# Three sign chunks made by GpSimd, and a variance product placed behind line products

### What does this kernel compute?

```python
# x: 16 x 224 x 224 x 32. _gn: normalized over H, W and pairs of channels.
x = x + shift(_gn(x))                 # layer 0: gather by an offset per image, zero outside
x = x + conv3x3(sign(_gn(x)), sum_m sign(W[m])) + bias                   # layer 1
x = x + relu(dct_fft_mix(_gn(x), R) + _gn(x) @ W.T + b)                  # layer 2
x = x + relu(dct_fft_mix(_gn(x), R) + _gn(x) @ W.T + b)                  # layer 3

sign(v) = where(v >= 0, 1, -1)
dct_fft_mix: DCT along one axis, FFT along the other, 32 x 32 modes kept,
             a channel mixing per mode, and back
```

### What does the change do?

Chunks 4, 5 and 6 of image 0's signs are made by GpSimd, after its gathers 4, 7 and 10 of image 1, each as one instruction of ten (or nine) lines. They have a semaphore of their own; those who wait for signs choose by chunk. VectorE's conv adds of units 7 to 12 wait for the chunk that reads their border line. Besides, TensorE issues the first spectrum's variance product before it turns a unit instead of behind it, and VectorE reads it before the conv add of that unit instead of behind it.

```diff
+        def wait_signs(engine, c):
+            if c in POOL_SIGNS:
+                engine.wait_ge(pool_sign_full, POOL_SIGNS.index(c) + 1)
+            else:
+                engine.wait_ge(sign_full, sum(a not in POOL_SIGNS for a in range(c + 1)))
...
             def load_edges(c):
-                sp.wait_ge(sign_full, c + 1)
+                wait_signs(sp, c)
...
+            def signs(c):                                     # on GpSimd
+                pool.wait_ge(main_full, 2 * (c - CSLOTS + 1))
+                rows = sign[c % CSLOTS].rearrange("p (l f) -> p l f", f=LW)
+                lo, hi = CHL * c - 1, min(CHL * c + CHL + 1, LINES)
+                if hi == LINES:
+                    nc.gpsimd.memset(rows[:, CHL + 1, 2:2 + SIZE], 1.0)
+                nc.gpsimd.tensor_scalar(
+                    rows[:, 0:hi - lo, 2:2 + SIZE],
+                    image[0][:, SIZE * lo:SIZE * hi].rearrange("p (l q) -> p l q", q=SIZE),
+                    m1[0][:], 2.0, ALU.is_ge, ALU.mult).then_inc(pool_sign_full, 1)
...
                 if j < UNITS:
                     gather(1, j)
+                if j in SIGNS_AFTER:
+                    signs(SIGNS_AFTER[j])
                 if j - MASK_LAG in POOL_MASKS:
                     mask_strip(j - MASK_LAG)
...
                 if n % 2 == 0:                                # TensorE, conv_line
-                    pe.wait_ge(sign_full, c + 1)
+                    wait_signs(pe, c)
...
                 if u == UNITS + 1:                            # VectorE, add
-                    dve.wait_ge(sign_full, CHUNKS + CSLOTS)
+                    wait_signs(dve, CHUNKS + CSLOTS - 1)
+                if ph == 0 and (n + 1) // 2 in POOL_SIGNS:
+                    wait_signs(dve, (n + 1) // 2)
...
+                    if u == UNITS + 3:
+                        take_var(use_spec(0, VAR))
                     add(ph, s)
...
                     if u == UNITS + 3:
-                        take_var(use_spec(0, VAR))
                         take_rows(0, 0)
...
-                    if s % 2 == 1 and s // 2 + CSLOTS < CHUNKS:
+                    if s % 2 == 1 and s // 2 + CSLOTS < CHUNKS and CHUNKS * ph + s // 2 + CSLOTS not in POOL_SIGNS:
                         signs(CHUNKS * ph + s // 2 + CSLOTS)
...
-UNIT_SLOTS = {UNITS + 2: ((), (), (MEAN,)), UNITS + 3: ((), (VAR,), (ROWS,)), UNITS + 4: ((), (), (ROWS + 1,)),
+UNIT_SLOTS = {UNITS + 2: ((), (), (MEAN,)), UNITS + 3: ((VAR,), (), (ROWS,)), UNITS + 4: ((), (), (ROWS + 1,)),
...
+SIGNS_AFTER = {4: 4, 7: 5, 10: 6}
+POOL_SIGNS = tuple(SIGNS_AFTER.values())
```

More of the change, by code:

```diff
@@ L236, in program @@
         shift_masked, shift_added = sem("shift_masked"), sem("shift_added")
-        sign_full = sem("sign_full")
+        sign_full, pool_sign_full = sem("sign_full"), sem("pool_sign_full")
         edge_full = [sem(f"edge_full{i}") for i in range(CSLOTS)]
```

### Where does the old version spend its time?

How to read it: one execution, slowest core, us unless ns; L and a number is a source line. 1 busy time by engine, 2 the same in 40 slices (tenths; PEclk the granted TensorE clock), 3 DMA queues, 4 the chain that set the end, 5 groups by cost and what they waited for, 6 DMA issues and landing times.

```text
span 418.4 us, 10121 instructions; the slowest of 8 cores (413.8 to 418.4 us)
## 1 busy us (share of the span) xinstructions
PE 335.8 (80%) x3688; PEld 202.9 (48%) x3688; DVE 265.5 (63%) x539; ACT 180.1 (43%) x360; POOL 80.8 (19%) x100
## 2 busy tenths in 40 slices
PE   0011002889899899999999999999999999999995
PEld 0011001445555545666556666665766664665443
DVE  2765678459997846747566346567345668467554
ACT  1009948249566627444556444547554432000000
POOL 9103720068720101321102114000200000200000
PEclk9999999799999989999999999999999999999999
DMA  7999996268813722987602737600810025682455
GB/s 197 330 323 331 301 321 206 46 185 244 229 52 70 246 75 81 296 278 228 202 1 63 244 101 199 207 1 2 246 60 2 2 90 188 200 327 119 175 219 222
DMA packets 20193, 72.27 MB, mean 173 GB/s; under 512 B 2736, under 2 KB 3376, under 8 KB 20144
## 3 DMA queue, kind: packets, MB, share of 16 engines
q0 software_dynamic: 10016, 41.16, 32.6%
q1 hardware_dynamic: 10128, 30.45, 21.5%
HBM read 55.49 MB, written 12.85 MB: 163 GB/s over the span
## 4 chain that ended last, share of the span: by engine, by line
PE 70%; DVE 13%; issue 7%; DMA 5%; SPq 2%; DVEq 1%; ACT 1%; POOL 0%; ACTq 0%; POOLq 0%
PE main L501 15%; PE turned L553 12%; PE main L467 8%; PE side L623 7%; PE vps L565 6%; PE main L516 5%; DMA image<-in_x 4%; PE main L482 3%; PE side L599 3%; PE side L606 3%; PE turned L501 3%; DVE image L978 2%; SPq L322 2%; DMA ring<-in_x,start 2%; DVE image L1042 1%
## 5 line engine op out<-in xcount | busy, mean ns | idle before, releaser
L745 ACT ACTIVATE tout<-turned 112x512 f32<-112x512 f32 x112 | 61.0, 595 | 109.2 <-PE turned L553 101.8
L501 PE MATMUL main<-image,wnorm 128*128 128x448 f32 x184 | 76.7, 552 | 0.9 <-DVE image L1051 0.6
L553 PE MATMUL turned<-slate,image 128*112 128x128 f32 x448 | 61.2, 280 | 4.4 <-DVE image L1042 4.1
L705 ACT ACTIVATE junk<-image,nk 128x896 bf16<-128x896 f32 x56 | 58.1, 1040 | 2.9 <-DVE image L1045 2.9
L553 PEld LDWEIGHTS turned<-slate,image 128*112 128x112 f32 x448 | 48.2, 135 | 20.8 <-issue 20.4
L401 POOL DMA_DIRECT2D ring<-in_R x44 | 23.8, 542 | 161.1 <-PE side L623 129.4
L501 PEld LDWEIGHTS main<-image,wnorm 128*128 128x128 f32 x184 | 32.9, 189 | 33.8 <-issue 33.7
L1045 DVE SCALAR_TENSOR_TENSOR image<-main,image 128x896 f32<-128x896 f32 x28 | 30.0, 1087 | 18.5 <-PE main L516 15.6
L1042 DVE SCALAR_TENSOR_TENSOR image<-main,cbias,image 128x896 f32<-128x896 f32 x28 | 32.0, 1143 | 14.4 <-PE main L488 8.7
L565 PE MATMUL vps<-tout,slate 112*32 112x128 f32 x896 | 36.0, 276 | 0.8 <-issue 0.7
L369 POOL DMA_INDIRECT ring<-in_x,start x19 | 22.3, 1175 | 59.9 <-DVE start L943 52.9
(11 more groups left out here) (188 smaller groups left out, 512.1 us busy)
## 6 DMA issues: line engine op xcount, KB each, us to landing
ring<-in_R POOLq DMA_DIRECT2D x44, 512.0 KB, 6.3
image<-in_x SPq DMA_DIRECT2D x28, 448.0 KB, 12.3
out<-image SPq DMA_DIRECT2D x26, 448.0 KB, 2.8
conv_in<-in_R POOLq DMA_DIRECT2D x8, 512.0 KB, 8.9
conv_in<-conv_in SPq DMA_DIRECT2D x20, 114.0 KB
rowspec<-in_R POOLq DMA_DIRECT2D x2, 512.0 KB, 6.5
shared<-shared SPq DMA_DIRECT2D x8, 114.0 KB
out<-image SPq DMA_DIRECT2D x4, 224.0 KB, 2.9
```

Of the source, the lines that this page charges most:

```text
L501: nc.tensor.matmul(banks[:, h, 0:PAIR], wnorm[b][:], image[b][:, first:first + PAIR], start=True, stop=False, skip_group_check=True)
L553: last = nc.tensor.transpose(turned[0:HALF, h, P * l:P * (l + 1)], image[b][:, first:first + HALF], con["k_ident"])
L705: nc.scalar.activation(junk[taken[0] % 2][:], view, func, accum_out=total, **scale_bias).then_inc(junk_done, 1)
L745: nc.scalar.activation(tout[u % TOUT][:, h, :], turned[0:HALF, h, :], ACT.Copy).then_inc(a_copied, 1)
```

### What were the times without the change?

| | |
|---|---|
| time, median of 3 runs | 418.55 us (418.32 to 419.0) |
| the profiled execution | 419.94 us |
| its span, slowest core (core 0) | 418.4 us |
| spans of the eight cores | 413.8 to 418.4 us |
| TensorE busy | 335.8 us, 80% |
| VectorE busy | 265.5 us, 63% |
| ScalarE busy | 180.1 us, 43% |
| GpSimd busy | 80.8 us, 19% |
| chain of waits, by engine | TensorE 70%, VectorE 13%, issue 7%, DMA 5% |

### Did it help?

The edit cost 3.1% of the run time.

The changed kernel takes 432.3 us (median of 4 runs, 430.16 to 435.0); before it was 418.77 us over the runs taken beside it. The ratio is 1.0309, 95% interval 1.026 to 1.0357: slower, by 13.5 us between the medians. The profiled execution took 433.37 us, its slowest core spans 431.8 us. Executions that took over 1.5% longer than the fastest of the same kernel are left out of the medians and ratios.

A forecast was written before the change was run, and what follows sets the result against it. TensorE was taken to bound the stretch from 86 to 186 us, so only its waits could be won: 0.9 (variance product) + 0.5 (conv add) = 1.4 us off 418.55 us, giving 417.1 us, range 415.3 to 419.6 us.

The forecast's parts named there:

- The size of a sign on GpSimd: GpSimd's sign chunks: at least 1.9 us for 2240 elements from its memset rate, estimated at 2.5 us each with reading.
- VectorE standing beside GpSimd: VectorE's adds with both inputs in SBUF may stand; of TensorE's 1.51 us conv-add wait, 0.5 us counted as won.
- The way to a slower end: Signs delay GpSimd's last strip mask, its shift add over 2 us; with 4 us signs near 421.5 us; slower 0.20.
- The variance product: TensorE's 1.99 us wait for VectorE's copy shrinks, against 0.4 us of new wait: net gain 0.7 to 1.1 us.
- The bonus: Four line products take 3.62 us after the idle wait; without it 1 to 2 us more could go, some cores only.

### Why was the prediction wrong?

It foretold 417.1 us (415.3 to 419.6); 432.3 us was measured.

**The main cause.** GpSimd needs 7.9 us for a sign chunk that VectorE makes in 1.4 us, 22.8 us for the three, in a stretch where VectorE has next to no slack (before, it was busy for 29.9 us of the 30 from 96 to 126 us on core 0) and takes GpSimd's results in order. These 22.8 us can be paid for in two ways, and either suffices. While GpSimd's instruction runs, a VectorE instruction with both inputs in SBUF stands: a strip mask of 0.33 us took 2.56, 8.17 and 4.42 us in the changed kernel, 14.2 us together (15.8 to 16.7 us on the other cores). And whatever GpSimd has behind the signs, gathers and strip masks of image 1, comes late. Standing without lateness (three GpSimd instructions like the signs, from zeros to zeros, behind its last mask, signs by VectorE) cost 16.6 us; lateness without computing (GpSimd resting 37.9 us in the same places) cost 30.3 us; lateness with the signs cut into single lines, 31.8 us of GpSimd and no VectorE instruction over 1.66 us, cost 21.0 us. A lateness of just 22.8 us without standing was not run. In the changed kernel the two lie over each other, since a VectorE that stands does not notice that the strip it needs next is late: it stood 14.2 us and waited only 2.3 us for masks. So its 13.5 us cannot be divided between them. The nearest pair of runs has three such GpSimd instructions whose output nobody reads, and all signs made by VectorE: between the gathers they cost 19.6 us, and behind the last mask, where nothing of GpSimd's is late, still 16.6 us, with intervals that overlap. Nor is the cause that the signs themselves came late: no row of VectorE or TensorE in the changed kernel waits for one, and the 19.6 us were lost with no sign made by GpSimd.

The conv adds, late behind all this, hold TensorE. Its waits for them grew by 8.5 us on core 0 (from 4.1 to 12.6 us), by 9.6 to 11.7 us on the other cores, where a core's span grew by 11.5 to 14.8 us.

**The size of a sign on GpSimd.** This is the step that failed first. The prediction took the rate of a fill with zeros (4096 elements in 3.52 us, 0.86 ns an element) as the least, and called 2.5 us an estimate for reading as well. Measured: 7.87 us for 2240 elements, 3.5 ns an element, four times as long as the fill, and 7.85 to 7.87 us on all eight cores. For an instruction that reads, compares and multiplies, the price of a fill that reads nothing lies far below. The trace of before had a warning: GpSimd's instruction of the same kind on a strip of 112 elements took 0.56 to 1.37 us, 5 ns an element or more, where VectorE's whole mask took 0.33 us. The Trainium skill ("GPSIMD Engine Reference", section "4.1 Engine selection") calls GpSimd's one-input elementwise work roughly line-rate; here it was 5 to 6 times slower than VectorE (7.87 against 1.38 us), and the measurement decides.

**VectorE standing beside GpSimd.** The prediction named it and let it take 1.0 us off a possible gain of 1.5. It was 14.2 us on core 0, as each sign held one VectorE instruction from that one's start on, the second sign for 7.8 us. The Trainium skill ("SBUF — State Buffer", section "SBUF: two separate sides") says that a GpSimd instruction that reads SBUF and a VectorE instruction with two SBUF inputs take turns at a shared port pair, for whole instructions. The 8.17 us beside a sign of 7.87 us agree with it, as do the conv adds, which read one input from PSUM and took their usual 1.14 to 1.15 us. The third mask does not: it ended 2.4 us before its sign did, and there the measurement decides.

**The way to a slower end.** It was named with the right chain (last strip mask late, sums of image 1 late) but sized with signs of at most 4 us: 421.5 us (its own terms, a loss of 5 us less a gain of 1.4, give 422.2). It looked only at the last mask and the add behind it; in fact every sign was paid for in VectorE's order at once, and little could be hidden. With VectorE keeping its three signs, GpSimd 37.9 us late cost 30.3 us, fills of zeros in the same places, 23.6 us in all, cost 18.9 us, and the three compare-and-multiply instructions of 22.8 us cost 19.6 us. In the changed kernel the same 22.8 us cost 13.5 us, but there VectorE had its three signs, some 4 us, taken off, and the variance product moved, which alone gave 1.0 to 1.6 us; added back, that is an estimate of 19 us.

**TensorE's clock.** The sum of the prediction had no term for what a wait does to it. After TensorE's wait of 7.17 us its eight turns took 1.92 us instead of 1.06, and the granted clock, 1.00 from 100 to 112 us, was 0.63 from 112 to 124 us and 0.80 up to 136 us. The same 3688 matmul instructions were busy for 340.8 us instead of 335.8 on core 0, and for 0.4 to 4.8 us more on the other cores. So most of the loss is waiting, and a smaller part is slower matmuls, an estimate of up to 5 us; no run held the clock to measure it apart.

**The variance product.** The mechanism held: expected was a net gain of 0.7 to 1.1 us from a wait of 1.99 us against 0.4 us of new wait. The wait became 0.29 us and the new one 0.49 us, so 1.2 us net. The bonus came too: the four line products behind the wait took 1.95 us instead of 3.62 on the slowest core. With this move alone the kernel took 420.54 us against 422.15 us, ratio 0.9976 with an interval up to 1.0007, so the gain in time is likely and not shown.

### What carries over to other kernels?

Before work goes to GpSimd because it has idle time, price it by a trace row of the same kind of instruction, with inputs, and not by a fill; then ask what stands behind it in GpSimd's queue and which VectorE instructions with two SBUF inputs, or like its sign (2240 elements in 1.38 us), will run beside it. Cutting the work into small pieces frees VectorE but lengthens the queue (22.8 to 31.8 us here), and moving it behind the queue still makes VectorE stand (16.7 us here). Idle tenths of an engine are no slack when another engine consumes its results in order. A VectorE row far above its usual length is standing, though the page books it as busy.

### What did the runs show of the hardware?

- GpSimd's compare-and-multiply from float32 to bf16 takes 7.87 us for 2240 and 7.09 us for 2016 elements, 3.5 ns an element; one line of 224 elements takes 1.0 to 1.2 us on average, so an instruction costs some 0.2 to 0.4 us beyond its elements (an estimate from 224 times 3.5 ns).
- A fill by GpSimd, which reads nothing, also holds VectorE's sign instruction (one float32 input, bf16 out): 7.04 us instead of 1.38. The sign started 1.1 us after a fill of 6.92 us and ended 1.2 us behind it. VectorE's masks and shift adds, with two SBUF inputs, kept their usual 0.33, 0.44 and 1.14 us beside the third fill.
- A VectorE instruction that stands beside a sign is not always let go at that sign's end. Beside the first two signs the masks ended 0.4 us before it; beside the third, of 2016 elements, the mask ended at 128.06 us, 2.4 us before GpSimd's 130.44, and further VectorE instructions with two SBUF inputs ran at their usual 0.44 and 1.14 us meanwhile. All eight cores show 4.41 or 4.42 us. Why the third differs stays open.
- Four tiny transfers issued by GpSimd, each waited for before the next, took 11 to 14 us, 2.2 to 5.1 us each.
